# Issuing the attention scores and values of two steps together in a transformer layer on eight cores

### What does this kernel compute?

```python
# x: (8, 2048, 1024); 8 heads of 256, keys and values from a latent of 64
def attn(x):
    q = (x @ Wq.T).reshape(b, t, 8, 256)
    kv_latent = x @ Wkv_down.T
    k = (kv_latent @ Wk_up.T).reshape(b, t, 8, 256)
    v = (kv_latent @ Wv_up.T).reshape(b, t, 8, 256)
    scores = jnp.einsum('bqhd,bkhd->bhqk', q, k) * 256 ** (-0.5)
    out = jnp.einsum('bhqk,bkhd->bqhd', softmax(scores), v)
    return out.reshape(b, t, 2048) @ Wo.T
x = x + attn(layernorm(x))
x = x + (silu(h @ w_gate.T) * (h @ w_up.T)) @ w_down.T   # h = layernorm(x), 3072 hidden
```

### Which lines change?

Every even step issues the scores of its own and of the next step, and then the values of the two steps before; an odd step issues only the other matmuls. The values of steps 0 to 3 of a unit are all issued at step 4. Other matmuls that stood at an even step move to the odd one behind it.

```diff
@@ -344,20 +344,20 @@
-                scores(s)
+                if kc % 2 == 0:
+                    scores(s)
+                    scores(s + 1)
+
+
+                    if u > 0 and kc == 0 or kc > 4:
+                        values(s - 2)
+                        values(s - 1)
+                    elif kc == 4:
+                        for i in range(4, 0, -1):
+                            values(s - i)
+                    continue
                 if u == 0 and kc in (1, 5, 9):
                     first_stats((kc + 3) // 4)
-                if u > 0 and kc == 0:
-                    values(s - 2)
-                elif u > 0 and kc == 1:
-                    values(s - 2)
-                elif kc == 3:
-                    values(s - 3)
-                elif kc == 4:
-                    values(s - 3)
-                    values(s - 2)
-                elif kc > 4:
-                    values(s - 2)
@@ -376,13 +376,13 @@
-                    if p in (1, 2) and kc == 12:
+                    if p in (1, 2) and kc == 13:
                         e.wait_ge(v_qp, u + 2)
                         fold_o(p - 1)
-                    if p == 3 and kc in (8, 12):
+                    if p == 3 and kc in (9, 13):
                         e.wait_ge(v_qp, u + 2)
-                        e.wait_ge(v_msb, 2 if kc == 8 else 3)
-                        fold_o(2 if kc == 8 else 3)
+                        e.wait_ge(v_msb, 2 if kc == 9 else 3)
+                        fold_o(2 if kc == 9 else 3)
@@ -402,13 +402,13 @@
-                    if p == 1 and kc in (4, 9, 11, 13):
-                        o = {4: 3, 9: 4, 11: 5, 13: 6}[kc]
+                    if p == 1 and kc in (5, 9, 11, 13):
+                        o = {5: 3, 9: 4, 11: 5, 13: 6}[kc]
...
-                    if p == 2 and kc == 4:
+                    if p == 2 and kc == 5:
```

### What did one profiled run look like?

How to read it: one execution, slowest core, us unless ns; L and a number is a source line. 1 busy time by engine, 2 the same in 40 slices (tenths; PEclk the granted TensorE clock), 3 DMA queues, 4 the chain that set the end, 5 groups by cost and what they waited for, 6 DMA issues and landing times.

```text
span 903.3 us, 11721 instructions; the slowest of 8 cores (897.1 to 903.3 us)
## 1 busy us (share of the span) xinstructions
PE 846.8 (94%) x3960; PEld 335.7 (37%) x3960; DVE 346.4 (38%) x396; ACT 321.4 (36%) x376; POOL 56.3 (6%) x104
## 2 busy tenths in 40 slices
PE   6577999999999999897999999999999999999998
PEld 2222232222222222243444444444444444444443
DVE  2653546556557646674121212222212121122222
ACT  1332687887878778712111111000011111110000
POOL 8000000000000000021000000000110000000000
PEclk9776999999999999999999999999999999999999
DMA  8999452000000000019231322100192212111223
GB/s 118 161 171 189 96 186 94 1 1 1 1 1 1 1 1 1 1 21 154 37 47 23 48 36 35 24 1 1 14 150 46 37 34 47 27 21 48 94 94 139
DMA packets 25750, 49.77 MB, mean 55 GB/s; under 512 B 1760, under 2 KB 5856, under 8 KB 25696
## 3 DMA queue, kind: packets, MB, share of 16 engines
q0 software_dynamic: 17264, 32.25, 23.1%
q1 hardware_dynamic: 8432, 16.78, 5.3%
HBM read 72.88 MB, written 8.39 MB: 90 GB/s over the span
## 4 chain that ended last, share of the span: by engine, by line
PE 86%; DVE 4%; ACT 4%; issue 2%; DMA 2%; ACTq 0%; POOL 0%; DVEq 0%; POOLq 0%
PE pm L473 18%; PE ps L433 12%; PE ps L438 12%; PE ps L302 8%; PE pu L316 7%; PE pu L433 6%; PE pu L438 6%; PE pu L318 5%; ACT att L498 3%; PE pm L290 3%; PE pm L325 3%; PE pm L225 2%; PE pm L272 2%; PE pm L217 2%; DMA xh<-x 1%
## 5 line engine op out<-in xcount | busy, mean ns | idle before, releaser
L498 ACT ACTIVATE att<-ps 128x1024 bf16<-128x1024 f32 x256 | 242.4, 1036 | 95.0 <-PE ps L302 94.7
L473 PE MATMUL pm<-hid,att 128*128 128x512 bf16 x768 | 166.1, 379 | 2.3 <-DVE hid L672 2.3
L522 ACT ACTIVATE kva<-ps 128x512 bf16<-128x512 f32 x64 | 38.2, 597 | 272.6 <-PE ps L433 272.6
L433 PE MATMUL ps<-xh,wgu 128*128 128x512 bf16 x512 | 122.0, 381 | 3.2 <-DVE xh L563 3.2
L438 PE MATMUL ps<-xh,wgu 128*128 128x512 bf16 x512 | 121.7, 381 | 0.0
L302 PE MATMUL ps<-att,kva 64*128 64x512 bf16 x512 | 98.1, 386 | 13.0 <-ACT att L498 11.0
L473 PEld LDWEIGHTS pm<-hid,att 128*128 128x128 bf16 x768 | 75.0, 98 | 93.4 <-issue 3.2
L672 DVE SCALAR_TENSOR_TENSOR hid<-ps,kva 128x512 bf16<-128x512 f32 x64 | 44.2, 691 | 169.1 <-PE ps L438 169.0
L316 PE MATMUL pu<-att,kvt 128*128 128x512 bf16 x256 | 100.2, 391 | 2.1 <-ACT att L498 1.6
L318 PE MATMUL pu<-att,kvt 128*128 128x512 bf16 x256 | 97.8, 382 | 0.0
L695 DVE TENSOR_TENSOR xr<-pm,xr 128x512 f32<-128x512 f32 x64 | 44.3, 692 | 124.1 <-PE pm L473 124.1
(11 more groups left out here) (74 smaller groups left out, 488.8 us busy)
## 6 DMA issues: line engine op xcount, KB each, us to landing
xr<-x SPq DMA_DIRECT2D x4, 2048.0 KB, 12.9
out<-xr SPq DMA_DIRECT2D x7, 1024.0 KB, 4.5
wgu<-wg POOLq DMA_DIRECT2D x24, 256.0 KB, 3.8
wgu<-wu POOLq DMA_DIRECT2D x24, 256.0 KB, 4.5
att<-wd POOLq DMA_DIRECT2D x24, 256.0 KB, 11.7
xh<-x POOLq DMA_DIRECT2D x4, 1024.0 KB, 26.0
xr<-wq POOLq DMA_DIRECT2D x8, 512.0 KB, 41.4
hid<-wo POOLq DMA_DIRECT2D x8, 512.0 KB, 62.9
```

What stands on the lines that cost most here:

```text
L433: m = e.matmul(G, WG[c % 2][:, k * 128:(k + 1) * 128], xh_at(k, tb), start=(k == 0), stop=(k == NCH - 1))
L473: m = e.matmul((M0, M1)[i % 2], WD[:, c * 1024 + o * 128:c * 1024 + (o + 1) * 128], hid_at(c, tb), start=(c == 0), stop=(c == NHALF - 1))
L498: e.activation(PT[s % NP], PS[s % 2], AF.Exp, scale=SC_ATTN).then_inc(a_exp, 1)
L522: e.activation(SILU[n % 4], GU[n % 3][0], AF.Silu, scale=INV127).then_inc(a_silu, 1)
```

### How fast was the old version?

| what | number |
|---|---|
| time, median of 3 runs | 905.03 us (903.37 to 905.37) |
| the profiled execution's own time | 905.07 us |
| its span on the slowest core (core 7); all cores | 903.3 us; 897.1 to 903.3 us |
| TensorE matmuls busy in the span | 846.8 us, 94% |
| ScalarE busy in the span | 321.4 us, 36% |
| exponentials, line 498, in the span | 256, mean 1036 ns, 95.0 us idle before them, 94.7 of it for the scores of line 302 |
| of them between 120 and 400 us | 219, busy 206.7 us, 50.6 us idle before them |
| TensorE and ScalarE busy between 320 and 360 us | 38.86 and 32.55 of 40 us |
| granted TensorE clock from 120 to 400 us | 1.00 |

### Did it help?

New time over old: 1.029, so slower.

The kernel after takes 931.0 us against 904.36 us before, 1.029 times as long, interval 1.0272 to 1.0308: 26.2 us slower by the ratio. The span of the profiled execution grew from 903.3 to 929.7 us, with all cores between 922.5 and 929.7 us. The median of 931.0 us counts one run of 1029.97 us, in which the cores of one die show a lower clock; every comparison here leaves such runs out, and the other four lie between 929.95 and 931.2 us.

A forecast was written before the change was run, and what follows sets the result against it. In the attention loop it took two chains of equal weight, ScalarE's exponentials and TensorE's matmuls, as the bound. Units at +1.3 to +2.0 us, taken as +1.1 over sixteen, gave about +17 us: 922 us, range 910 to 931.

The forecast's parts named there:

- The wait inside every pair: Attention loop: second scores wait for the exponential before the pair's own; 2.10 us against ScalarE's 1.83, 0.13 us lost per pair.
- The saved turns: Attention loop on TensorE: one turn from scores to values and one back saved; two steps fall from 1.72 to about 1.5 us.
- After the queries: ScalarE's wait behind the queries matmuls: 2.0 us idle in place of 1.45.
- Beside projections: Pairs neighbouring a projection in the attention loop: each gets back about 0.2 us.
- The way to the other side: Attention loop: second scores seldom wait, 0.2 us saved in half of 128 pairs, 13 us, 892 us; faster given chance 0.08.
- the discount: Attention units: +1.3 to +2.0 us each taken as +1.1 on the mean over sixteen, since first and last differ.

### Why was the prediction right, and what it sized wrongly?

The forecast was 922 us in a range of 910 to 931, slower; measured was 931.0 us, on the range's upper edge. The direction and the mechanism held: waits between two engines that pass work through two score buffers. The sum, 17 us, was too small for the 26.2 us measured. That the time still lies in the range is luck.

**The main cause.** The held values: the change issues the values of steps 0 to 3 of each unit together, behind the scores of step 5, which wait for the exponential of step 3. TensorE idles 1.11 and 0.52 us, then does eight values matmuls in a row while ScalarE runs dry: 1.01 us before step 6, or 1.88 with a projection, where the kernel before had 0.15 and 1.02 us before step 5. With the values of steps 0 and 1 issued at step 2 instead, the kernel took 913.44 us, so 17.6 of the 26.2 us went. Put alone into the kernel before, the held values made it 16.3 us slower (920.79 us).

The forecast priced them at 1.1 us per unit, as a wait. In the traces the wait is 0.86 us in most units, and there is a second part that the forecast had no term for: behind this wait TensorE's clock falls for short stretches, and each makes its unit 1.5 to 1.7 us longer. From unit 1 to the end of attention, the kernel after is 15.0 us longer on the median core than the one with the values of steps 0 and 1 at step 2: 11.7 for the waits and 3.3 for the clock. The rest of the 17.6 us lies outside this stretch and was not looked into.

**The wait inside every pair.** With two score buffers, the forecast chained the second scores of a pair to the exponential just before the pair's own: 2.10 us through TensorE where ScalarE needs 1.83, so 0.13 us lost per pair. Without other matmuls the trace shows four exponentials and a gap of 0.15 us, 3.92 us for two pairs where the kernel before needs 3.66 (four at 0.92): 0.13 us per pair, as forecast. With the values of steps 0 and 1 at step 2, the pairs alone still made the kernel take 1.0093 times as long as the one before, 8.4 us. That the wait and not the pairing is at fault was shown by halving the exponential (the second head left out): pairs then took 883.4 us against 895.2 and 897.8 for single steps, and 876.6 with the values of steps 0 and 1 at step 2 as well. The Trainium skill (TensorE: Matmul & The Clock Gate, The mechanism, on what overlaps and what doesn't) says that matmuls keep program order and are not reordered. By that rule everything behind a waiting scores matmul waits with it, and the trace agrees: while scores waited until 182.21 and again until 183.13 us, the values of steps 0 and 1 stood ready behind them (their exponentials had ended at 179.2 us, VectorE's copy at 180.3) and did not run.

**The saved turns.** A pair changes from scores to values and back once, where two single steps do it twice. Forecast: two steps fall from 1.72 to about 1.5 us of TensorE. Measured with the short exponential: 1.51 to 1.56. That was right. The Trainium skill (TensorEngine Tiling (Array Packing), Key Properties) states that changing the tiling mode drains TensorE, without a price. The trace agrees that such a turn costs: a values matmul starts 0.32 us behind scores of 64 rows, and 0.22 us behind another values matmul.

**After the queries.** ScalarE waits while TensorE computes the queries of the next unit. Forecast 2.0 us idle, measured 1.88, against 1.45 before.

**Beside projections.** The forecast had neighbouring pairs give back about 0.2 us each. In a row of three the second and third do (0.43 and 0.48 us idle where single steps have 0.65), but the first costs 1.01 where single steps have 0.58, and all is gone: 1.92 us in sum against 1.88. With pairs only beside other matmuls the kernel took 908.5 us, 2.8 us slower than before. The way to the other side that the forecast named, 892 us because TensorE's other matmuls keep it behind ScalarE, is refuted by this.

**What was sized wrongly.** The forecast summed each unit to +1.3 to +2.0 us and then took +1.1 as the mean over sixteen units, on the word that the first and last differ. The traces give just those +1.3 to +2.0 us in the units of later blocks (18.67 to 20.01, 19.53 to 20.88, 17.34 to 19.14, 21.04 to 23.08). Inside that sum some errors cancel: the held values and the queries were priced too high (1.1 us for 0.86, 0.55 for 0.43), and the gain beside projections did not come. But the early units are not cheaper: unit 1 went from 18.87 to 20.21 us on the two cores whose clock stayed up in it, and to 21.85 on the other six. At full clock fifteen units make 22.7 us, 1.5 each, in place of 17: the discount had no row behind it. The lower clock adds 3.3, which makes the 26.0 us by which this stretch grew on the median core.

### What carries over to other kernels?

When two engines pass work through two buffers, each instruction put ahead of another in an in-order queue also puts its wait there: before merging steps, add up the path from a buffer's release to its next use and compare it with the other engine's pace for the same work. Spread a backlog (here the values held back while the sums are copied out) over the next steps as early as its inputs allow; caught up at once, it starves the partner, and the wait ahead of it can cost clock as well. A saving on an engine is worth only what the other engine lets through, and halving the other engine's work shows at once whether it is real.

### What did the runs show of the hardware that was not expected?

TensorE's clock fell for short stretches in the kernels that hold the values. From the start of unit 1 to the end of attention the granted clock stayed at full speed on all eight cores of the kernel before, and of the kernel after with the values of steps 0 and 1 at step 2. In the kernel after it fell twice on six cores and once on the other two; in the kernel before with the held values alone, four times on seven cores and twice on the eighth. All 14 falls of the kernel after came right behind the waits of 1.11 and 0.52 us in front of held values. Each cost some 1.7 us of TensorE's full-speed time, and its unit took 1.5 to 1.7 us longer. On the median core that is 3.3 us of the kernel after, and 6.6 us of the kernel with the held values alone.

Windows of the kernel after on its slowest core (busy time of TensorE, its weight loads, VectorE, ScalarE and GpSimd, then granted clock, DMA share and GB/s):

```profile
347.00:349.00 2.00, 0.66 (x6) 0.12 (x2) 1.87 (x2) 1.79 (x2) 0.00 (x0) 1.00 0.00 0
349.00:350.00 1.00, 0.71 (x4) 0.27 (x5) 1.00 (x1) 1.00 (x3) 0.00 (x0) 0.86 0.00 0
350.00:351.00 1.00, 1.00 (x4) 0.42 (x3) 0.90 (x1) 0.98 (x2) 0.00 (x0) 0.50 0.00 0
351.00:352.00 1.00, 1.00 (x4) 0.30 (x2) 0.90 (x2) 0.00 (x0) 0.00 (x0) 0.50 0.00 0
```

TensorE had been busy for 0.66 of the 2 us before, waiting for the exponentials of steps 2 and 3; then the clock fell to half (1.2 GHz) while it did the eight held values. ScalarE's gap there, in its timeline, is nearly twice that of the same place in the block before:

```profile
269.80 3.77 ACT L498 ACTIVATE att<-ps 128x1024 bf16<-128x1024 f32 x4 [1.88 <-PE ps L302]
...
354.55 3.77 ACT L498 ACTIVATE att<-ps 128x1024 bf16<-128x1024 f32 x4 [3.56 <-PE ps L302]
```

The same wait stands in every unit and most passed at full clock; what decides which of them the clock falls on was not tried.

The clock also explains unit 1, which rose by 2.98 us on the median core. In six of the eight cores one of the falls lies in it, worth 1.64 us; the two cores without it rose by 1.34 us, as in later units.
